# Causal attention: the hyperbolic shift parts are made in place in three partition groups and picked by a selecting operand

### Which function is being tuned?

```python
def _hyp_attn(q, k, v, curv):
    eps = 1e-06
    tq = jnp.sqrt(1.0 / curv + jnp.sum(q * q, axis=-1, keepdims=True))
    tk = jnp.sqrt(1.0 / curv + jnp.sum(k * k, axis=-1, keepdims=True))
    inner = jnp.einsum('bhtd,bhsd->bhts', q, k) - tq * jnp.swapaxes(tk, -1, -2)
    arg = jnp.maximum(-curv * inner, 1.0 + 1e-07)
    dis = jnp.sqrt(1.0 / curv) * jnp.arccosh(arg)
    scores = 1.0 / (eps + dis) + _causal_bias(q.shape[-2], k.shape[-2], q.dtype)
    return jnp.einsum('bhts,bhsd->bhtd', jax.nn.softmax(scores, axis=-1), v)
```

### What does the change do?

The rows that are transposed get the same four head values four times over, at columns 0, 32, 64 and 96 of a 128-wide tile (`neg_h`, `spread_h`), so that the transposed shifts stand in partitions 0-3, 32-35, 64-67 and 96-99. The first part is copied over all 128 partitions, the second overwrites partitions 64 to 127 and the third 96 to 127, each computed in its own partitions, so `stack` has part one in rows 0-3, part two in 64-67 and part three in 96-99. A matmul with `pick[:, a]`, which is one in rows a, 64+a and 96+a and zero elsewhere, takes the place of the matmul with three rows of ones; it contracts over 128 partitions instead of 3. The three DMAs of the hyperbolic parts are gone. The transposes stand ahead of main unit 3 instead of behind product group 1, and VectorE's negations and splits move ahead with them.

```diff
-        qs = sb("qs", [PARTS, 2, NHYP, T], BF16)
-        ones = sb("ones", [PARTS, 128], BF16)
+        stack = sb("stack", [128, 2, T], BF16)
+        pick = sb("pick", [128, NHYP, 128], BF16)
...
@@ gpsimd
+            for j, at in enumerate((0, 64, 96)):
+                nc.gpsimd.affine_select(out=pick[:], in_=pick[:], compare_op=ALU.not_equal, fill=1.0, base=-at,
+                                        pattern=[[-1, NHYP], [0, 128]], channel_multiplier=1).then_inc(masked, 1)
+                pool.wait_ge(masked, 17 + j)
...
-                nc.gpsimd.tensor_tensor(spread_h[:, u], neg_h_rest[:, u].to_broadcast([128, NHYP]),
-                                        block_mask[:], ALU.mult).then_inc(S["spread"].sem, 1)
+                nc.gpsimd.tensor_tensor(spread_h[:, u].rearrange("p (r w) -> p r w", r=4)[:, :, 0:NHYP],
+                                        neg_h_rest[:, u].unsqueeze(2).to_broadcast([128, 4, NHYP]),
+                                        block_mask[:].unsqueeze(1).to_broadcast([128, 4, NHYP]), ALU.mult)\
+                    .then_inc(S["spread"].sem, 1)
...
                 if here[MAIN]:
                     spread_hyp(now, u)
-                    lay(now, u, 1)
                 if here[PRE]:
                     spread_plain(then, tu)
-                    lay(then, tu, 0)
+                    lay(then, tu)
@@ tensor
                 if s == 3:
-                    over(bank, 0, T, ones[:], qs[:, u, a, 0:T])
-                    last = over(bank, T, T - 128, ones[:], qs[:, u, a, 128:T])
+                    over(bank, 0, T, pick[:, a], stack[:, u, 0:T])
+                    last = over(bank, T, T - 128, pick[:, a], stack[:, u, 128:T])
...
-            def turn(n, u, p):
+            def turn(n, u, p, posts):
                 pe.wait_ge(S["spread"].sem, S["spread"].at(n, 3 if p else 2))
-                pe.wait_ge(S["out"].sem, S["out"].at(n, 0) if p else S["out"].at((n[0], n[1] - 1), 2))
-                count = NHYP if p else NS
+                if p:
+                    pe.wait_ge(S["rest"].sem, S["rest"].at(n, 1))
+                if posts or not p:
+                    pe.wait_ge(S["out"].sem, S["out"].at((n[0], n[1] - 1), 3 if p else 2))
+                count = 128 if p else NS
...
                 emit((MAIN, 2), (PRE, 4), (PRE, 5))
+                if mains:
+                    turn(now, u, 1, posts)
                 emit((MAIN, 3), (PRE, 6), (PRE, 7), (PRE, 8))
...
                 emit((MAIN, 4), (PRE, 9))
                 if posts:
+                    if mains:
+                        pe.wait_ge(S["rest"].sem, S["rest"].at(now, 2))
                     turn_back(post, pu, 3)
                 emit((MAIN, 5), (PRE, 10))
                 products(1)
-                if mains:
-                    turn(now, u, 1)
...
                 if mains:
-                    pe.wait_ge(laid[u][1], LAID * (mi + 1))
+                    pe.wait_ge(S["lo"].sem, S["lo"].at(now, 2))
                 emit((MAIN, 12))
@@ scalar
+            def first_part_hyp(n, u):
+                act.wait_ge(S["turn"].sem, S["turn"].at(n, 2))
+                nc.scalar.copy(stack[:, u], ps[:, TURNED, 0:T]).then_inc(S["hi"].sem, 1)
+
+            def second_part_hyp(n, u):
+                act.wait_ge(S["rest"].sem, S["rest"].at(n, 2))
+                nc.scalar.copy(stack[64:128, u], rest_h[64:128]).then_inc(S["mid"].sem, 1)
...
                 if mains:
+                    first_part_hyp(now, u)
                     exponential(now, u, b, 3)
-
+                    second_part_hyp(now, u)
                     exponential(now, u, b, 4)
                     exponential(now, u, b, 5)
-                    first_part(now, u, mi, 1)
                 if pres:
                     log_of_square(then)
...
                     exponential(now, u, b, 9)
-                    second_part(now, u, 1)
                     exponential(now, u, b, 10)
@@ vector
+            def remainder_hyp(n, u):
+                dve.wait_ge(S["hi"].sem, S["hi"].at(n, 2))
+                nc.vector.tensor_tensor(rest_h[64:128], ps[64:128, TURNED, 0:T], stack[64:128, u], ALU.subtract)\
+                    .then_inc(S["rest"].sem, 1)
+
+            def third_part_hyp(n, u):
+                dve.wait_ge(S["mid"].sem, S["mid"].at(n, 2))
+                nc.vector.tensor_tensor(stack[96:128, u], rest_h[96:128], stack[96:128, u], ALU.subtract)\
+                    .then_inc(S["lo"].sem, 1)
...
                 if pres:
-                    for a in range(1, NHYP):
-                        tops(then, b, a)
-                        raw(then, tu, b, a)
-                    top_scores(then, tu, b)
+                    tops(then, b, 1)
+                    raw(then, tu, b, 1)
+                    tops(then, b, 2)
                 if mains:
                     negate_tops(now, u)
-
                 if pres:
+                    raw(then, tu, b, 2)
+                    tops(then, b, 3)
+                    raw(then, tu, b, 3)
+                if mains:
+                    remainder_hyp(now, u)
+                if pres:
+                    top_scores(then, tu, b)
                     clamp(then, tu)
-                    largest(then, tu, b, 0)
-                    square(then, tu)
+                if mains:
+                    third_part_hyp(now, u)
                 if posts:
                     divide(post, pu, pi, 3)
                 if pres:
-                    largest(then, tu, b, 1)
-                if mains:
-                    remainder(now, u, 1)
-                if pres:
-                    largest(then, tu, b, 2)
-
-                    largest(then, tu, b, 3)
+                    largest(then, tu, b, 0)
+                    square(then, tu)
+                    for h in range(1, 4):
+                        largest(then, tu, b, h)
```

More of the change, by code:

```diff
@@ L1341, in attention_causal @@
         neg_rest = sb("neg_rest", [128, 2, 2])
-        neg_h = sb("neg_h", [128, 2, 2, NHYP])
+        neg_h = sb("neg_h", [128, 2, 2, 128])
         neg_h_rest = sb("neg_h_rest", [128, 2, 1])
         spread_s = sb("spread_s", [128, 2, NS])
-        spread_h = sb("spread_h", [128, 2, NHYP])
+        spread_h = sb("spread_h", [128, 2, 128])
         top = sb("top", [128, 3, NHYP])
@@ L1349, in attention_causal @@
         hu = sb("hu", [128, ALL])
-        shift = sb("shift", [NS, 2, 2, PARTS, T], BF16)
-        rest = sb("rest", [NS, 2, 2, T])
+        shift = sb("shift", [NS, 2, PARTS, T], BF16)
+        rest = sb("rest", [NS, 2, T])
+        rest_h = sb("rest_h", [128, T])
         probT = sb("probT", [128, 2, 4 * W + REST])
@@ L1359, in attention_causal @@
                                                           ("x_loaded", "y_loaded", "z_loaded", "v_loaded", "stored"))
-        laid = [[sem(f"laid{u}{p}") for p in range(2)] for u in range(2)]
+        laid = [sem(f"laid{u}") for u in range(2)]
         S = signals(ctx, nc, "g", look=LOOKS, looked=LOOKS, s=16, exp=17, shifted=NHYP, topm=1, topw=2, wc=1, hu=1,
-                    hl=1, root=1, z=1, l1=1, l2=5, score=1, hneg=2, negm=1, spread=3, turn=2, hi=2, rest=2, mid=2, lo=2,
+                    hl=1, root=1, z=1, l1=1, l2=5, score=1, hneg=3, negm=1, spread=3, turn=2, hi=2, rest=2, mid=2, lo=2,
                     pv=GROUPS, oT=GROUPS, back=GROUPS, rec=GROUPS, out=GROUPS)
-        CLEARED, READY = 17, 6
+        CLEARED, READY = 19, 6
         block = ctx.enter_context(nc.Block())
@@ L1518, in spread_hyp, with lay @@
                 pool.sem_inc(passed, 1)
-                nc.gpsimd.tensor_tensor(spread_h[:, u], neg_h_rest[:, u].to_broadcast([128, NHYP]),
-                                        block_mask[:], ALU.mult).then_inc(S["spread"].sem, 1)
-            def lay(n, u, p):
-                pool.wait_ge(S["lo"].sem, S["lo"].at(n, p + 1))
+                nc.gpsimd.tensor_tensor(spread_h[:, u].rearrange("p (r w) -> p r w", r=4)[:, :, 0:NHYP],
+                                        neg_h_rest[:, u].unsqueeze(2).to_broadcast([128, 4, NHYP]),
+                                        block_mask[:].unsqueeze(1).to_broadcast([128, 4, NHYP]), ALU.mult)\
+                    .then_inc(S["spread"].sem, 1)
+            def lay(n, u):
+                pool.wait_ge(S["lo"].sem, S["lo"].at(n, 1))
                 pool.sem_inc(passed, 1)
                 for part in range(PARTS):
-                    to = qs[part:part + 1, u, :, :] if p else q[DEEP + part:DEEP + part + 1, u, 0:NS, 0:T]
-                    pool.dma_start(to, shift[0:NHYP if p else NS, u, p, part, :]).then_inc(laid[u][p], 16)
+                    pool.dma_start(q[DEEP + part:DEEP + part + 1, u, 0:NS, 0:T], shift[:, u, part, :])\
+                        .then_inc(laid[u], 16)
             def body(i, b, here, earlier, posts):
@@ L1543, in _ @@
                 S[x].give(pe)
-            pe.wait_ge(masked, 16)
+            pe.wait_ge(masked, 19)
             def halves(bank, first, second):
@@ L1605, in main @@
                     if s == 3:
```

(52 more changed lines are left out.)

### What does the profiler show before the change?

How to read it: one execution, slowest core, us unless ns; L and a number is a source line. 1 busy time by engine, 2 the same in 40 slices (tenths; PEclk the granted TensorE clock), 3 DMA queues, 4 the chain that set the end, 5 groups by cost and what they waited for, 6 DMA issues and landing times. The chain is left out here.

```text
span 5190.8 us, 89697 instructions
## 1 busy us (share of the span) xinstructions
PE 3979.1 (77%) x25263; PEld 2487.8 (48%) x25263; DVE 3421.8 (66%) x7428; ACT 2100.0 (40%) x3970; POOL 647.6 (12%) x1107
## 2 busy tenths in 40 slices
PE   6999799500088888667666776688799999799998
PEld 5777688400055555344443444466534444355544
DVE  4555444588867777656555555477677777477777
ACT  1222244575433333355555555333256666211110
POOL 0111000000000000011111111122211111122221
PEclk9999999755589999777678666799889999899999
DMA  2222244588944444443334333388744544211110
GB/s 82 74 74 75 74 180 175 187 253 326 376 115 129 130 125 128 90 81 73 71 73 79 71 71 71 95 194 191 176 114 122 126 118 121 71 55 55 50 56 28
DMA packets 511104, 617.02 MB, mean 119 GB/s; under 512 B 64889, under 2 KB 431580, under 8 KB 511004
## 3 DMA queue, kind: packets, MB, share of 16 engines
q1 hardware_dynamic: 498684, 614.41, 42.8%
q0 software_dynamic: 12320, 1.40, 0.2%
HBM read 345.06 MB, written 269.21 MB: 118 GB/s over the span
## 5 line engine op out<-in xcount | busy, mean ns | idle before, releaser
L1231 PE MATMUL ps<-k_downT,f_o 128*91 128x256 f32 x1152 | 259.7, 385 | 457.9 <-DVE f_o L1139 457.8
L3134 PE MATMUL ps<-m_we,m_xT 128*128 128x512 f32 x1104 | 507.6, 604 | 0.0
L2465 DVE TENSOR_REDUCE e_neg<-ps 128x2 f32<-128x546 f32 x512 | 369.7, 723 | 121.4 <-PE ps L2240 112.4
L1231 PEld LDWEIGHTS ps<-k_downT,f_o 128*91 128x91 f32 x1152 | 182.8, 161 | 526.6 <-issue 460.0
L2402 ACT ACTIVATE e_probT<-ps 128x546 f32<-128x546 f32 x512 | 320.6, 627 | 231.5 <-PE ps L2246 227.2
L1551 PE MATMUL ps<-g_mask_main,c_identb 128*128 128x256 bf16 x512 | 176.3, 344 | 228.6 <-DMA g_qs<-g_shift 224.3
L3069 DVE SCALAR_TENSOR_TENSOR m_acc<-ps,m_weight,m_acc 128x256 f32<-128x256 f32 x552 | 257.6, 480 | 118.8 <-PE ps L3134 105.0
L3134 PEld LDWEIGHTS ps<-m_we,m_xT 128*128 128x128 f32 x1104 | 203.7, 193 | 213.6 <-issue 196.5
L587 DVE TENSOR_REDUCE b_new<-b_gu 128x1 f32<-128x1638 f32 x64 | 119.0, 1859 | 211.1 <-ACT b_gu L654 211.1
L2240 PE MATMUL ps<-e_k,e_q 96*128 96x273 bf16 x1024 | 213.1, 292 | 28.9 <-POOL e_block_mask L2198 16.7
L654 ACT COPY b_gu<-ps 128x273 f32<-128x273 f32 x384 | 148.5, 387 | 188.6 <-PE ps L692 188.6
(11 more groups left out here) (369 smaller groups left out, 9254.1 us busy)
## 6 DMA issues: line engine op xcount, KB each, us to landing
s_gate<-b_gu SPq DMA_DIRECT2D x32, 819.0 KB, 4.1
s_up<-b_gu SPq DMA_DIRECT2D x32, 819.0 KB, 3.7
c_g<-s_gate SPq DMA_DIRECT2D x32, 819.0 KB, 7.3
s_gated<-c_g SPq DMA_DIRECT2D x32, 819.0 KB, 8.7
d_g<-s_gated SPq DMA_DIRECT2D x32, 819.0 KB, 10.2
d_u<-s_up SPq DMA_DIRECT2D x32, 819.0 KB, 10.4
s_o<-d_o SPq DMA_DIRECT2D x32, 819.0 KB
f_o<-s_o SPq DMA_DIRECT2D x32, 819.0 KB, 4.8
```

Source lines behind the costliest of these rows:

```text
L1231: last = nc.tensor.matmul(ps[0:R, t // 2, (t % 2) * D:(t % 2 + 1) * D], o[:, u, k, t * R:(t + 1) * R], downT[:, k, :], start=(k == 0), sto ...
L2465: nc.vector.tensor_reduce(neg[:, u, g // 2, :, 4 * (g % 2) + a], ps[:, bank:bank + 2, 0:T], AX.X, ALU.max, negate=True).then_inc(S["looked ...
L3134: last = nc.tensor.matmul(ps[0:R, EBANK[m % 4], :], xT[:, u, k, t * R:(t + 1) * R], we[:, k, 2 * p:2 * p + 2, :].rearrange("p e d -> p (e ...
```

### How long did it take before?

| what | value |
|---|---|
| time, median of 3 runs | 5189.42 us (5186.82 to 5193.51) |
| the profiled execution: its time / its span | 5192.48 us / 5190.8 us |
| granted TensorE clock, whole span | 0.854 |
| TensorE busy | 3979.1 us, 77% |
| VectorE busy | 3421.8 us, 66% |
| ScalarE busy | 2100.0 us, 40% |
| GpSimd busy | 647.6 us, 12% |
| causal attention (2184 to 3302 us): TensorE / VectorE / ScalarE / GpSimd busy | 767.0 / 640.6 / 611.7 / 136.1 us of 1118 |
| causal attention: granted clock, DMA share | 0.72, 0.37 |

### Faster or slower?

New time over old: 0.9577, so faster.

The changed kernel takes 4971.84 us (median of 4 runs, 4964.19 to 4975.84) where the one before, run again beside it, takes 5190.66 us: a ratio of 0.9577, 95% interval 0.9561 to 0.9594. That is 219 us less.

The account below looks back on a forecast made before the run. No engine is full; TensorE's wait for the transfers holds each attention batch. Net 6.9 - 2.7 = 4.2 us times 31 is 130 us, less about 4 at the start: 5189 - 126 = 5063; predicted 5060 us, 8 in 10 between 5010 and 5110.

Parts of the forecast that it names:

- The wait for the transfers: TensorE in each causal attention batch stands for three small hyperbolic-part transfers, 7.3 us each batch; the change removes this wait.
- The first stretch: From the square's logarithm to the plain shifts' first part: that part comes at about 2713.4 instead of 2720.32, 6.9 us earlier.
- The clock "could add some": TensorE's granted clock, falling less after a shorter stall, could add some gain; no size was given.
- The move ahead: Transposes before the fourth main unit wait for the scores' tops; the next logarithm starts some 2.7 us later each batch.
- The old wait for the division: The transposes' wait for the division, 3.0 us a batch, goes, but VectorE is busy then: counted as nothing.
- 4 us at the start: The additional clearing and three selections at the start were put at about 4 us of cost.
- The way to slower: Transposes' wait in both in-order queues starts the square's chain over 7 us later: period 34.6 us, about 5215 us; slower 0.03.

### Why was the prediction wrong in size?

The main cause of the outcome: in the kernel before, TensorE stood idle 7.3 us in every batch until three small transfers of the hyperbolic shift parts had landed, and then ran at half clock for 4.5 to 13 us; the changed kernel has the parts ready in time. The stage fell from 1130.1 to 905.9 us, 224 us, against 219 us in the whole time. Two runs show that readiness is the cause, not the form: with the transposes and splits only moved ahead and the transfers kept, the kernel took 4958 us; with the parts only made in place and nothing moved, it took 4917 us; the whole change takes 4972 us. The clock has its share in the gain: with TensorE kept busy in the old wait and the wait left as it was, the kernel took 5118 us where the one before took 5184 us beside it.

The steps that failed are two terms of the sum, by about as much each. The gain in the stretch behind the logarithm was put at 6.9 us a batch and measured 8.38; what the move gives back was put at 2.7 and measured 1.23. Together that is 2.95 us a batch, 91 us in 31 batches. The path was right in both. Point by point:

- **The wait for the transfers is on the path and goes.** Right. It was 196.5 us in 27 batches, and no such wait is left.
- **The first stretch, from the logarithm of the square to the plain shifts' first part, shortens by 6.9 us.** The mechanism held, the size did not: it is 8.38 us on average, from 19.23 to 10.85. Two things were off, by 0.7 us each. The one batch that was read took 18.48 us there, and the mean batch took 19.23. And the end was put at 11.6 us behind the logarithm where it came at 10.85, as ScalarE runs from the logarithm of the distance to the first part without a gap.
- **The clock "could add some" and entered the sum as nothing.** This was put at nothing without a price, and it has one: with 60 additional matmuls a batch in the stall, and wait and transfer as before, the kernel fell by 66 us, the first stretch by 1.91 us a batch. A part of that was in the sum unseen, as the batch that was read had a slow stretch of its own behind its stall, 4.6 us, where most had 11 to 13. The four batches from 2700 us on with such a short stretch took 18.5 to 18.8 us from the logarithm to the first part; the thirteen ahead of them, eleven with a long one, took 19.1 to 20.2. The granted clock of the kernel before was 0.80 from 2700 to 2804 us and 0.71 from 2353 to 2700 (the number behind the last count of instructions below). So the 0.75 us by which the batch that was read was short goes with the clock; no run isolates it.

```profile
2353.00:2700.00 347.00, 241.45 (x2386) 153.80 (x2384) 198.82 (x437) 191.09 (x340) 42.58 (x90) 0.71 0.36 73
2700.00:2804.00 104.00, 64.02 (x724) 41.90 (x725) 60.91 (x136) 57.50 (x103) 12.76 (x27) 0.80 0.38 76
```

- **The move ahead gives 2.7 us a batch back.** It was there, by the path named: the transposes wait 1.7 us for GpSimd's spread and VectorE's fourth reduction 1.4 us behind them (2 us were forecast). The stretch from the first part to the next logarithm grew by only 1.23 us, from 15.32 to 16.55. With the parts in place and nothing moved it is 14.94. So the move itself costs 1.61 us, 1.1 less than forecast, and taking the stall away gives 0.38 us in this stretch too, which the forecast did not have. GpSimd's spread, taken at 0.85 us from the trace of before, takes 0.22 us in its new place; that fits 0.6 of the 1.1.
- **The old wait for the division counts for nothing when it goes.** Nothing speaks against it. With the parts in place and the old order this wait was 3.4 us a batch, and that kernel is the fastest of all. It also shows the price of the move: 55 us by the times and 49 by the ratios, 44 of them in the stage.
- **4 us at the start.** Near: from VectorE's first clearing to the first look it took 16.1 us instead of 13.2, 2.9 us more.
- **The way to slower,** by which the move would start the square's chain over 7 us later in each batch, did not come: that stretch grew by 1.23 us.

On the clock, the rows show two levels, 1.2 and 2.4 GHz: a 256-column mask matmul takes up to 0.42 us where 0.50 is granted (2715.6 to 2719.6 us in the kernel before) and 0.27 to 0.28 where it is 1.00 (2700.0 to 2707.8). The page "TensorE: Matmul & The Clock Gate" of the Trainium skill, "What's actually happening", says that hardware gates this clock by how busy the array has been of late. The run that kept TensorE busy in its wait agrees: 0.28 us for the mask right behind it, where 0.39 and then 0.42 stood before.

### What carries over to other kernels?

A wait on the path is worth its own length and the clock that the engine loses by standing; price the second from the rows at both levels, or fill the wait with harmless matmuls once to measure it (here 66 us). Average a stretch over many batches before it enters a sum: one batch in a quicker phase was 0.75 us short. When a change removes a wait in two ways at once, try each alone: either was enough here, and moving the transposes on top of making the parts in place only added its price, about 50 us.

### What did the runs show of the hardware?

**GpSimd's small multiply took four times as long beside VectorE's wide clamp.** The multiply of the spread took 0.85 us in the kernel before and 0.22 us in the changed one, though it now writes 16 columns instead of 4. With the parts in place and the old order, it takes the long time again, in its wide form:

```profile
2548.14 1.04 DVE L1941 TENSOR_SCALAR g_hw<-g_hw 128x1698 f32<-128x1698 f32 x1
...
2548.42 0.84 POOL L1524 TENSOR_TENSOR g_spread_h<-g_neg_h_rest,g_block_mask 128x16 f32<-128x16 f32 x1 [4.84 <-DVE g_neg_h L1958]
```

It starts 0.28 us into VectorE's `tensor_scalar` over 1698 columns and ends at 2549.26, 0.08 us behind it. The Trainium skill, page "SBUF — State Buffer", "Who interferes with whom", says that VectorE in a two-port mode and GpSimd exclude each other for a whole instruction. These rows agree with it; no row names the clamp's mode, and no run here varied the clamp by itself.

**The same small transfer landed in half the time in its other place.** The median from issue to landing was 5.1 us in the kernel before and 2.5 us with the transposes moved ahead. In one batch of each, the DMA engines' busy share was 0.86 from 2709.4 to 2715.6 us in the former and 0.49 from 2541.4 to 2545.5 us in the latter. That their load is the cause is argued from these two windows and was not tried by itself.
